# A row scatter in which rows without a slot get addresses behind the table, in place of a bound that skips them

### What is the reference?

```python
weights, idx = jax.lax.top_k(scores, TOP_K)             # TOP_K = 2
flat_e = idx.reshape(-1)                                # 16384 pairs of token and expert
tok = jnp.repeat(jnp.arange(N), TOP_K)
oh = jax.nn.one_hot(flat_e, N_EXP, dtype=jnp.int32)
pos = (jnp.cumsum(oh, axis=0) * oh).sum(-1) - 1
valid = pos < CAPACITY                                  # CAPACITY = 1024, N_EXP = 8
pos_c = jnp.where(valid, pos, 0)
vmask = valid.astype(x.dtype)[:, None]
exp_x = jnp.zeros((N_EXP, CAPACITY, d), x.dtype)
exp_x = exp_x.at[flat_e, pos_c].add(xf[tok] * vmask)
h = jnp.einsum('ecd,edf->ecf', exp_x, c_fc)
a, g = jnp.split(h, 2, axis=-1)
h = jax.nn.silu(a) * g
exp_out = jnp.einsum('ecf,efd->ecd', h, c_proj)
gathered = exp_out[flat_e, pos_c]
w = weights.reshape(-1)[:, None] * vmask
out = (gathered * w).reshape(N, TOP_K, d).sum(axis=1)
```

### What was edited?

The scatters have no bound any more. The table becomes four times as long (32768 rows, of which the first 8192 are the slots), and a row without a slot is sent to one of the rows from 16384 on. GpSimd makes a constant of 128 x 64 x 2 such row numbers, all different, once at the start. VectorE makes the row number with two instructions where it had one: the mark "over the limit" times the constant, and the larger of that and the slot. The second waits for the first.

```diff
--- before.py
+++ after.py
@@ -18,7 +18,7 @@
 SCORE_SCALE = 1.0 / D ** 0.25
 
 COL_EXP, COL_W, COL_TOK, ROW = E, E + 2, E + 4, E + 8
-OUT_OF_TABLE = float(1 << 20)
+OUT_OF_TABLE = 1 << 14
 LN_EXP_SET = 6
 GROUP = 4
 RING = 20
@@ -53,7 +53,7 @@
     NCH = NBLK // CB
     SLOTS = NEXP * CAP
     x_rows = x.rearrange("b s e -> (b s) e")
-    table = nc.dram_tensor("slot_table", [SLOTS, ROW], F32, kind="Internal").ap()
+    table = nc.dram_tensor("slot_table", [2 * OUT_OF_TABLE, ROW], F32, kind="Internal").ap()
 
     with ExitStack() as ctx:
         def sb(name, shape, dt=F32, scope=ctx):
@@ -108,6 +108,7 @@
             lam_sum = one("lam_sum", [P, 2])
             lam_exp = one("lam_exp", [P, 2])
             neg_lam = one("neg_lam", [P, 1])
+            dropped = one("dropped", [P, NT, 2])
             lnwb = one("lnwb", [P, 2])
             lnwb_s = one("lnwb_s", [P, 2])
             eps_ln = one("eps_ln", [P, 1])
@@ -176,7 +177,7 @@
 
         x_loaded = [sem(f"x_loaded{c}") for c in range(RING // GROUP)]
         wqk_loaded, wv_loaded, x_first, w_loaded, wo_loaded = (sem(n) for n in "wqk_loaded wv_loaded x_first w_loaded wo_loaded".split())
-        consts, pool_chain = sem("consts"), sem("pool_chain")
+        consts, pool_chain, drop_ready = sem("consts"), sem("pool_chain"), sem("drop_ready")
         lam_chain, lam_ready, bias_chain = sem("lam_chain"), sem("lam_ready"), sem("bias_chain")
         filled = sem("filled")
         means_done, weights_centred, qk_means_used = sem("means_done"), sem("weights_centred"), sem("qk_means_used")
@@ -356,7 +357,7 @@
                 past(sp, hit_ready, n, 2)
                 past(sp, wsel_ready, n, 2)
                 past(sp, toks_ready, n, 2)
-                src = table.rearrange("(n b p) w -> n p b w", b=CB, p=P)
+                src = table[0:SLOTS, :].rearrange("(n b p) w -> n p b w", b=CB, p=P)
                 s = src[n] if isinstance(n, int) else src[bass.ds(n, 1)].rearrange("n p b w -> (n p) b w")
                 sp.dma_start(xe[b][:, :, :], s).then_inc(xe_loaded[b], 16)
 
@@ -415,6 +416,8 @@
                             allow_small_or_imprecise_dtypes=True))
             chain(pool.iota(tok_all[:, :], pattern=[[P, NT]], base=0, channel_multiplier=1,
                             allow_small_or_imprecise_dtypes=True))
+            chain(pool.iota(dropped[:, :, :].rearrange("p t k -> p (t k)"), pattern=[[P, 2 * NT]], base=OUT_OF_TABLE, channel_multiplier=1,
+                            allow_small_or_imprecise_dtypes=True))
             chain(pool.memset(g_before[0][:, :], 0.0))
             chain(pool.memset(bias_parts[:, :], 0.0))
             chain(pool.memset(rows[:, :, :], 0.0))
@@ -463,7 +466,7 @@
                 for k in range(2):
                     pool.indirect_dma_start(
                         out=table, out_offset=bass.IndirectOffsetOnAxis(ap=g_slot[g % SLOT_BUFS][:, j, k:k + 1], axis=0),
-                        in_=rows[:, r, :], in_offset=None, bounds_check=SLOTS - 1, oob_is_err=False,
+                        in_=rows[:, r, :], in_offset=None, 
                     ).then_inc(scattered[r], 16)
 
             def step(i):
@@ -1255,8 +1258,10 @@
 
                 n, gb = GROUPS[g], g % 2
                 past(dve, over_ready, g)
-                nc.vector.scalar_tensor_tensor(out=g_slot[g % SLOT_BUFS][:, 0:n, :], in0=g_over[gb][:, 0:n, :], scalar=OUT_OF_TABLE,
-                                               in1=g_slotf[gb][:, 0:n, :], op0=ALU.mult, op1=ALU.add).then_inc(slot_ready, 1)
+                f = FIRST[g]
+                nc.vector.tensor_tensor(g_over[gb][:, 0:n, :], g_over[gb][:, 0:n, :], dropped[:, f:f + n, :], ALU.mult).then_inc(drop_ready, 1)
+                past(dve, drop_ready, g)
+                nc.vector.tensor_tensor(g_slot[g % SLOT_BUFS][:, 0:n, :], g_over[gb][:, 0:n, :], g_slotf[gb][:, 0:n, :], ALU.max).then_inc(slot_ready, 1)
 
             def step(i):
                 if live(i - 2):
```

### What does the profiler show before the change?

One profiled execution on the slowest core, in us unless ns is written; L12 is line 12 of the kernel. 1 busy time (PEld: TensorE's weight loads), 2 busy tenths in 40 slices (PEclk: granted clock), 3 DMA queues, 4 the chain that ended last, 5 costly groups with the idle time before them and its releaser, 6 DMA issues. The chain is left out here.

```text
span 680.6 us, 13126 instructions
## 1 busy us (share of the span) xinstructions
PE 642.9 (94%) x3750; PEld 523.0 (77%) x3750; DVE 527.5 (78%) x1181; ACT 490.1 (72%) x1703; POOL 512.5 (75%) x300
## 2 busy tenths in 40 slices
PE   8799999999999999999999998199999999999992
PEld 5477777778778778777777776188898898889882
DVE  4999999999999999999999998424465446465440
ACT  2679889889888988988988989525555455455441
POOL 4666699889889889889889888716567576675563
PEclk9899999999999999999999999789999999999997
DMA  7991122222222222121111001134565664764443
GB/s 203 345 362 51 46 98 80 80 94 80 80 95 80 79 101 72 56 73 32 33 32 33 1 31 33 33 96 117 80 150 117 111 145 78 162 142 70 64 54 38
DMA packets 57886, 63.46 MB, mean 93 GB/s; under 512 B 7497, under 2 KB 53678, under 8 KB 57824
## 3 DMA queue, kind: packets, MB, share of 16 engines
q1 hardware_dynamic: 42176, 45.39, 20.6%
q0 software_dynamic: 15360, 17.08, 14.4%
q10 hardware_dynamic: 288, 0.27, 0.1%
HBM read 27.57 MB, written 43.78 MB: 105 GB/s over the span
## 5 line engine op out<-in xcount | busy, mean ns | idle before, releaser
L236 POOL TENSOR_TENSOR v_prod<-w_att,v_sb 128x2048 f32<-128x2048 f32 x62 | 233.5, 3766 | 28.4 <-DVE w_att L1134 25.4
L464 POOL DMA_INDIRECT slot_table<-rows,g_slot x128 | 130.3, 1018 | 31.5 <-issue 30.4
L490 POOL DMA_INDIRECT out_dram<-y_sb,e_tok x64 | 99.8, 1560 | 62.9 <-ACT y_sb L747 45.0
L1094 DVE TENSOR_TENSOR qk_prod<-bank_qk,k_sb 128x2048 f32<-128x2048 f32 x64 | 145.7, 2277 | 1.9 <-ACT k_sb L539 1.9
L1101 DVE TENSOR_REDUCE bank_s<-qk_prod 128x128 f32<-128x2048 f32 x64 | 146.0, 2281 | 0.1
L874 PE MATMUL bank_a<-ident,v_prod 128*128 128x128 f32 x1024 | 122.6, 273 | 2.1 <-POOL v_prod L236 2.1
L874 PEld LDWEIGHTS bank_a<-ident,v_prod 128*128 128x128 f32 x1024 | 115.9, 141 | 9.7 <-POOL v_prod L236 2.4
L851 PE MATMUL bank_qk<-wqkv,xT 128*128 128x512 f32 x256 | 122.1, 600 | 0.1
L851 PEld LDWEIGHTS bank_qk<-wqkv,xT 128*128 128x128 f32 x256 | 47.6, 190 | 35.1 <-issue 30.9
L862 PE MATMUL bank_v<-wqkv,xT 128*128 128x265 f32 x256 | 68.9, 392 | 1.9 <-ACT v_sb L575 1.9
L897 PE MATMUL bank_wo<-wo_s,aT_n 128*128 128x265 f32 x256 | 68.0, 387 | 0.2 <-DVE aT_n L1142 0.2
(11 more groups left out here) (208 smaller groups left out, 1439.4 us busy)
## 6 DMA issues: line engine op xcount, KB each, us to landing
slot_table<-fill SPq DMA_DIRECT2D x8, 1056.0 KB, 13.5
out_dram<-x_ring SPq DMA_DIRECT2D x16, 512.0 KB
xe<-slot_table SPq DMA_DIRECT2D x15, 528.0 KB, 3.8
x_ring<-in_L_attn_x_dram SPq DMA_DIRECT2D x15, 512.0 KB, 3.7
w<-in_L_ffn_c_fc_dram SPq DMA_DIRECT2D x8, 768.0 KB, 5.3
w<-in_L_ffn_c_proj_dram SPq DMA_DIRECT2D x8, 384.0 KB, 6.0
slot_table<-rows,g_slot POOLq DMA_INDIRECT x128, 2.4
out_dram<-fill SPq DMA_DIRECT2D x1, 1024.0 KB, 12.2
```

The lines of the kernel that those rows point to most:

```text
L236: eng.tensor_tensor(v_prod[b][:, :, :].rearrange("p m (n e) -> p m n e", n=H), w_att[b][:, :, :].rearrange("p n m -> p m n").unsqueeze(3). ...
L464: pool.indirect_dma_start(out=table, out_offset=bass.IndirectOffsetOnAxis(ap=g_slot[g % SLOT_BUFS][:, j, k:k + 1], axis=0), in_=rows[:, r, ...
L490: pool.indirect_dma_start(out=out, out_offset=bass.IndirectOffsetOnAxis(ap=e_tok[n % 2][:, k:k + 1], axis=0), in_=y_sb[n % 2][:, k, :], in ...
L1094: nc.vector.tensor_tensor(qk_prod[b][:, :].rearrange("p (n m f) -> p n m f", n=H, m=H), q4, k4, ALU.mult).then_inc(qk_multiplied, 1)
```

### How long did it take before?

| what | us |
|---|---|
| median of three runs | 682.59 |
| lowest and highest | 682.02, 682.64 |
| the profiled execution, its own time | 682.69 |
| its span in the trace | 680.6 |
| VectorE busy (share of the span) | 527.5 (78%) |
| GpSimd busy | 512.5 (75%) |
| TensorE matmuls busy, ends modelled | 642.9 (94%) |
| ScalarE busy | 490.1 (72%) |
| 128 scatters to the table, GpSimd busy, mean of one | 130.3, 1.018 each |
| 64 adding DMAs to the output, GpSimd busy, mean of one | 99.8, 1.560 each |

### What happened to the run time?

The kernel now needs 2.6% more time.

The changed kernel takes 700.48 us (median, 699.17 to 701.11), the kernel before 682.61 us timed beside it (682.02 to 684.47). The ratio is 1.0257, with a 95% interval of 1.0245 to 1.0269: slower by 17.9 us.

What follows compares the result with a forecast made beforehand. The prediction took VectorE to bound the first stage and GpSimd alone the handover to the experts. It summed +3.0 (added instruction) - 0.5 (scatters) + 0.3 (later landing) to about +2.8 us: 685.4 us, range 680.5 to 692.

Steps and rivals of the forecast that it cites:

- The step that the added instruction and its wait cost 0.2 us per group: First stage, VectorE: one more small instruction per group, 0.15 us, 0.2 us with the wait; over 15 groups about 3.0 us.
- The step that VectorE is the limit of the first stage, so that all that is added to it comes on top: First stage: VectorE, busy 99.7 of every 100 us, is the limit, so its added instructions add about 3.0 us.
- The step that a scatter without its bound costs 0.02 us less: GpSimd's scatters: about 0.02 us less each, nothing in the first stage, some 0.5 us over the handover's 22.
- The reading that all of the last 22 scatters take 0.97 us: Handover before the experts: GpSimd issues its last 22 scatters back to back, each 0.97 us with 0.30 us ahead.
- The step that the last scatter lands 0.3 us later: End of the handover: dropped rows are written now, doubling late traffic, which may make the last scatter land 0.3 us later.
- The rival in which the bound costs much, with 679.9 us: Handover: 0.25 us less per scatter gives back 5.5 us, time 679.9 us; faster by over 0.2% had chance 0.25.
- The rival in which GpSimd becomes slower and the time passes 740 us: First stage: if adding DMAs' 1.55 us came from the missing bound, GpSimd would limit, time past 740 us; chance 6%.

### Why the prediction had the direction and missed the size

**The main cause.** The changed kernel takes 700.48 us against 682.61 us because the new VectorE multiply (128 x 8 numbers) reads both operands from SBUF while GpSimd is in a 3.77 us product that also reads SBUF, and is held until that product ends: 1.38 us in place of 0.15 us. With only the mark "over the limit", one of the multiply's two operands, moved to PSUM, the multiply took 0.15 us and the kernel 684.1 us. That one location is worth 16 of the 18 us. The other way round, moving the slot number of the kernel before from PSUM to SBUF, with no instruction added, cost as much (701.7 us): there the comparison with the limit, which then had two SBUF operands, took 1.71 us in place of 0.15 us.

The Trainium skill, "SBUF — State Buffer", section "Who interferes with whom", says that a VectorE instruction with two SBUF inputs contends with a GpSimd instruction that reads SBUF, because its second input comes through a read interface that the two engines share, and that one with at most one SBUF input, outside VectorE's two-port modes, does not. The traces agree: in the changed kernel, in the same kernel with the bound put back, and in the kernel before with its slot number in SBUF, the held instructions end 0.02 to 0.04 us after the GpSimd product, and small ones with one operand in SBUF and one in PSUM run beside it in 0.14 to 0.16 us.

**The step that the added instruction and its wait cost 0.2 us per group.** This step failed. It took the price of the old instruction, 0.15 us, for the new one. That price was of an instruction with one operand in PSUM, and this operand's place is what made it cheap. In the first stage of the kernel before no VectorE instruction with two SBUF operands starts inside a GpSimd product once the scatters run (80 to 405 us), so its trace has no price there for such an instruction beside one. The new one measured 1.38 us in 12 groups and 1.2 us in the first and the last full one. In the four last groups it took 0.16 us; GpSimd has no product left then, only scatters. The forecast also counted 15 groups in which VectorE is full, where there are 14: 18 less these four. No rival of the prediction had an instruction that is held.

**The step that VectorE is the limit of the first stage, so that all that is added to it comes on top.** True for the large cost and not for the small one. Measured between the starts of VectorE's score products, one for each tile, four tiles take 25.4 us before and 26.6 us after. The tile with the multiply grows from 6.53 to 7.97 us (1.44), and the next ones give back 0.25 us. Over twelve such groups the time goes from 304.5 to 319.0 us: 14.5 us of the 14.9 us by which the stage is longer. The first held multiply adds 1.25 us more; against it, the trace of the changed kernel is 0.7 us ahead before it comes. The six traces differ by up to 1.5 us at that point, so the parts of the span are good to about a microsecond. With the mark in PSUM the tile grows by 0.20 us (6.53 to 6.73), the next tile falls by 0.17 us (5.95 to 5.78), and four tiles again take 25.4 us. So at a busy share of 99.7% VectorE still had some 0.2 us of room per group, and the 3 us that were forecast for an unhindered instruction did not come where it was unhindered: the stage was 0.4 us longer in that kernel. That the direction came right was therefore luck in the main: without the hold, which was not forecast, the kernel would have been 1.4 us slower and not 17.9 us.

**The step that a scatter without its bound costs 0.02 us less.** The sign was right in the handover and the size was half: 0.96 us after 0.97 us, some 0.2 us over the scatters there where 0.5 us were forecast. Over all 128 scatters the mean did not fall (1.020 us after 1.018 us). With only the bound taken away, the table made longer and the dropped rows written behind the slots, the kernel took 683.36 us (ratio to the kernel before 1.0005, 0.9993 to 1.0017), and with the bound put back into the changed kernel 700.39 us. In the kernel's time neither the bound nor the 8.6 MB of extra rows shows. The reading that all of the last 22 scatters take 0.97 us was not right either: in the kernel before two of them take 2.39 and 1.41 us, beside a product and a subtraction that VectorE does.

**The step that the last scatter lands 0.3 us later.** It was more. From the end of GpSimd's last scatter to the experts' first load it took 1.36 us before. In the three kernels without the bound it was 1.86 us (the changed kernel), 2.25 us (the mark in PSUM) and 2.63 us (only the scatter half of the change); with the bound put back into the changed kernel it was 1.64 us, and in the kernel before with its slot number in SBUF 1.35 us. The handover, from the end of GpSimd's last product to that load, is 1.6 us longer in the changed kernel. Of this, 0.5 us is the landing and 1.0 us is GpSimd's idle time ahead of its first scatter. The view puts this wait down to a ScalarE write of rows (L628). But in the kernel before the same write of that tile ends at 412.05 us, when the scatter has been running since 411.79 us, and in the changed kernel the scatter starts 0.94 us after the row numbers are done (426.71 to 427.65 us), as in the group at 293 us (293.60 to 294.54 us). So the times point to the last held multiply, though no run isolates this wait: the four last groups show no cost, as forecast, but the one ahead of them does.

**The rival in which the bound costs much, with 679.9 us.** It did not come, and its sum was off: taking 5.5 us from a forecast that already had 0.5 us for the same scatters counts these twice, and by its own terms the time is 680.4 us.

**The rival in which GpSimd becomes slower and the time passes 740 us.** That a missing bound explains the 1.55 us of the adding DMAs is refuted: scatters without one take 1.00 us (median).

What stays open: the expert stage is 0.9 us longer in the trace of the changed kernel (234.4 us against 233.5 us). In the four other kernels it lasts 233.2 to 233.7 us; the one with the whole change but the mark in PSUM has 233.4 us. So neither the scatters nor the added instruction explain it, and what does is not known.

### What carries over to other kernels?

Price a new VectorE instruction by where its operands lie and by what GpSimd does at that moment, not by its element count: where GpSimd runs long SBUF instructions, a tiny VectorE instruction with two SBUF operands can cost as much as the rest of the GpSimd instruction. Keep one of the two operands in PSUM, or put the instruction where GpSimd has only scatters. The first was tried here and gave back 16 us of 18; the second was not tried, but the multiplies of the four last groups, which lie beside scatters, took 0.16 us each. A duration of a thousand nanoseconds on 128 x 8 numbers is the sign to look for, and the engine that holds it is the one whose instruction ends at the same instant.

### What did the runs show of the hardware that was not expected?

The kernel before already had the sign, in its second stage. Its conversion of four numbers per partition (e_tok) takes 0.16 or 0.17 us in ten of the 16 chunks and 1.63 to 2.83 us in the six in which a GpSimd subtraction of weights (w_lo) runs beside it; first VectorE's line, then GpSimd's:

```profile
573.08 2.83 DVE L1335 CAST e_tok<-xe 128x4 int32<-128x4 f32 x1 [0.87 <-DMA out_dram<-y_sb,e_tok]
```

```profile
572.38 3.51 POOL L283 TENSOR_TENSOR w_lo<-w,w_hi 128x1536 fp32r<-128x1536 f32 x1 [1.47 <-ACT w_hi L696]
```

Both end within 0.02 us of each other (575.91 and 575.89 us), so here it is an instruction with a single SBUF operand that is held. The same section of the Trainium skill, "SBUF — State Buffer", "Who interferes with whom", says that copies and casts can enter a mode that takes the shared pair of ports, when their operands meet its conditions. The trace agrees with the holding; which mode this cast used it does not show.

GpSimd can be held as well. The two last products of the first stage run on VectorE, with both operands in SBUF, and one scatter beside each takes 2.84 or 2.40 us in place of 0.96 us. In the timeline of the changed kernel, first VectorE's lines and then GpSimd's:

```profile
428.67 2.29 DVE L237 TENSOR_TENSOR v_prod<-w_att,v_sb 128x2048 f32<-128x2048 f32 x1
432.66 2.29 DVE L237 TENSOR_TENSOR v_prod<-w_att,v_sb 128x2048 f32<-128x2048 f32 x1
```

```profile
428.96 2.84 POOL L467 DMA_INDIRECT slot_table<-rows,g_slot  x1 [0.30 <-issue]
432.11 0.98 POOL L467 DMA_INDIRECT slot_table<-rows,g_slot  x1 [0.31 <-issue]
433.39 2.40 POOL L467 DMA_INDIRECT slot_table<-rows,g_slot  x1 [0.30 <-issue]
```

Both long scatters end 0.84 us after VectorE's product (431.80 after 430.96, 435.79 after 434.95). That is 1.9 and 1.4 us on the path of the handover. The kernel before has it as well, with 1.5 and 1.4 us:

```profile
413.24 2.52 POOL L464 DMA_INDIRECT slot_table<-rows,g_slot  x1 [0.30 <-issue]
417.36 2.39 POOL L464 DMA_INDIRECT slot_table<-rows,g_slot  x1 [0.30 <-issue]
```

The same section of the Trainium skill, "SBUF — State Buffer", "Who interferes with whom", infers that making a DMA's descriptors on GpSimd needs the shared write interface, which a product of two tensors does not take. These scatters took longer beside such products, and the measurement decides. No run here takes the products off VectorE, so that the products cause it rests on the times alone. The reverse does not hold: the changed kernel's last four multiplies, with two SBUF operands, take 0.16 us beside a running scatter.
